# Two pairs of tiles of the first dense layer summed among the one-hot steps of a graph layer

**Profiler page.** The page is one execution under the profiler, slowest core; times in us unless marked ns, Lnnn a source line. Parts: engine busy times, 40 slices in busy tenths (PEclk is TensorE's granted clock), DMA queues, the critical chain, the costliest instruction groups (busy, mean ns, idle before and its releaser), DMA issues. The chain is left out here.

```text
span 3127.8 us, 51060 instructions
## 1 busy us (share of the span) xinstructions
PE 2570.3 (82%) x14238; PEld 1580.2 (51%) x14238; DVE 1929.9 (62%) x4802; ACT 1418.8 (45%) x3757; POOL 170.6 (5%) x160
## 2 busy tenths in 40 slices
PE   0776555758688888877699999999799999967997
PEld 0334333324344444433388888886344444444665
DVE  8788899799888889899932222222233333346555
ACT  0786456257566666676712222222112222244666
POOL 0000000000000000000000000000011111114000
PEclk9888788789899999999999999999899999988999
DMA  5000000012144243333464444443644444401000
GB/s 169 19 19 14 9 12 14 29 71 83 71 142 137 95 144 121 107 125 114 170 221 152 148 147 140 151 149 123 204 138 136 139 142 137 136 22 38 22 25 29
DMA packets 167919, 317.90 MB, mean 102 GB/s; under 512 B 30227, under 2 KB 139540, under 8 KB 167764
## 3 DMA queue, kind: packets, MB, share of 16 engines
q1 hardware_dynamic: 115860, 230.55, 23.3%
q10 hardware_dynamic: 51776, 85.24, 7.5%
q0 software_dynamic: 128, 0.26, 0.1%
HBM read 203.09 MB, written 112.92 MB: 101 GB/s over the span
## 5 line engine op out<-in xcount | busy, mean ns | idle before, releaser
L1132 PE MATMUL banks<-outer,ring 128*128 128x512 f16 x2450 | 543.9, 381 | 16.5 <-DMA outer<-table,heavy 8.9
L1129 PE MATMUL banks<-tabs,ring 128*128 128x257 f16 x2450 | 542.2, 274 | 8.0 <-DMA ring<-counts 8.0
L1130 PE MATMUL banks<-tabs,ring 128*128 128x256 f16 x2450 | 542.1, 273 | 0.0
L781 ACT ACTIVATE ring<-banks 128x512 f16<-128x512 f32 (+1 forms) x637 | 366.9, 576 | 359.8 <-POOLq L632 356.6
L1099 PE MATMUL banks<-ring 128*128 128x512 f16 x1102 | 334.7, 416 | 120.1 <-SPq L526 55.4
L1132 PEld LDWEIGHTS banks<-outer,ring 128*128 128x128 f16 x2450 | 239.3, 98 | 302.1 <-issue 22.4
L782 ACT ACTIVATE banks<-banks 128x512 f32<-128x512 f32 (+1 forms) x637 | 368.3, 578 | 0.0
L1736 DVE TENSOR_SCALAR ring<-val,outer 128x512 f16<-128x512 f16 x1102 | 316.1, 346 | 16.0 <-PE banks L1099 15.6
L1099 PEld LDWEIGHTS banks<-ring 128*128 128x128 f16 x1102 | 153.1, 146 | 278.3 <-issue 236.2
L1129 PEld LDWEIGHTS banks<-tabs,ring 128*128 128x128 f16 x2450 | 238.4, 97 | 40.9 <-issue 8.5
L1130 PEld LDWEIGHTS banks<-tabs,ring 128*128 128x128 f16 x2450 | 239.2, 98 | 29.4
(11 more groups left out here) (349 smaller groups left out, 3415.6 us busy)
## 6 DMA issues: line engine op xcount, KB each, us to landing
ring<-counts SPq DMA_DIRECT2D x98, 800.0 KB, 4.7
counts<-ring ACTq DMA_DIRECT2D x84, 896.0 KB, 3.9
ring<-counts SPq DMA_DIRECT2D x98, 768.0 KB, 4.1
outer<-in_fw SPq DMA_DIRECT2D x8, 1024.0 KB, 12.1
outer<-in_x SPq DMA_DIRECT2D x5, 1280.0 KB, 13.5
x_transposed<-xT SPq DMA_DIRECT2D x50, 128.0 KB, 1.7
outer<-in_x SPq DMA_DIRECT2D x25, 256.0 KB, 2.8
xT<-x_transposed SPq DMA_DIRECT2D x25, 256.0 KB, 2.8
```

Source lines behind the costliest of these rows:

```text
L781: act.activation(held[:, b, 0:q, c, :], cell_bank.rearrange("p (q r) -> p q r", r=P), ACT.Copy, scale=0.25).then_inc(s_cell, 1)
L1129: mm(o[:, 0:D + 1], a, xtab[l][:, cb, D:2 * D + 1], start=cb == 0, stop=False)
L1130: m = mm(o[:, 0:D], a, xtab[l][:, cb, 0:D], start=False, stop=cb == NT - 1)
L1132: m = mm(o, a, xtab[l][:, cb, 0:2 * D], start=cb == 0, stop=cb == NT - 1)
```

**Old kernel.**

| | us |
|---|---|
| median of three runs | 3129.34 (3128.06 to 3129.57) |
| the profiled execution's own time | 3129.49 |
| its span from the first to the last instruction | 3127.8 |
| steps on PE (L1099), first and last start | 590.0 and 1556.8 |
| first dense layer on PE (L1130), first and last start | 1565.4 and 2156.0 |
| mean granted TensorE clock | 0.941 |

**Reference program.**

```python
def _gnn_layer(x, row, col, W, b, g, beta):          # run twice, with W0 and W1
    neigh = x[col]
    agg = jax.ops.segment_sum(neigh, row, num_segments=n)
    deg = jnp.maximum(segment_sum(ones, row), 1.0)[:, None]
    h = (x + agg / deg) @ W.T + b
    ...                                              # layer norm with g and beta, then silu
x = x + gnn(xn, edges) + mix(xn)                     # mix: linear attention with instance norms
x = x + ffn(layernorm(x))                            # two of eight experts, chosen by a router
```

**Change tried.** Four things are done at once:

- `table0` and its stores move from groups 424 to 544 to groups 142 to 406, one pair at each eleventh group. The last piece moves from groups 481 to 504 to groups 424 to 447.
- In the last 90 groups of steps (456 to 546) PE also adds up the first four tiles of the first dense layer, one or two blocks behind each group's steps, in banks 4 to 7 (`ahead`): seven half tiles, 172 blocks. The eighth half (24 blocks) follows the last step. SP loads their slabs into `outer` at groups 452 to 546 (`slab_ahead`). The blocks of remainders of these four tiles are added in the layer.
- The dense layer starts with pair 2. DVE takes `z_tile` of the four tiles, `z_low`, `normal_h` and `outcome` of pair 0, and then goes on with `layer(2)`. The weights' maxima follow `layer(2)`, `layer(3)` and `layer(4)`, three each, and their loads stand ahead of the slabs of pairs 3, 4 and 5; `expert_maxima` and `expert_scales` move to pair 5. The hardware loop starts with pair 6.
- `hot_c` gets a third buffer, and DVE waits for the steps 16 back and not 8 back before it writes one.

```diff
-TABLE_AT = {424 + 5 * i: i for i in range(NP)}
-PIECE_AT = {PB[q] // 4 - 31: q for q in range(1, len(PB) - 1)}
+TABLE_AT = {142 + 11 * i: i for i in range(NP)}
+PIECE_AT = {PB[q] // 4 - (31 if q < len(PB) - 2 else 88): q for q in range(1, len(PB) - 1)}
...
-WLOAD_AT = {PB[-2] // 4 + 2 + 2 * n: n for n in range(3)}
+AHEAD_AT, AHEAD_END = 456, 546
+AHEAD = [(k, cb) for k in range(7) for cb in range(*((0, 25) if k % 2 == 0 else (25, 49)))]
...
+def ahead_group(m):
+    return AHEAD_AT + m * (AHEAD_END - AHEAD_AT) // len(AHEAD)
...
+SLAB_AT = {**{AHEAD_AT - 4 + k: k for k in range(4)}, **{AHEAD_LAST[k] + 2: 4 + k for k in range(4)}}
...
             sp.wait_ge(s_step, STEPS)
-            for p in range(3):
+            load_slabs(0, 2)
...
+            for p in range(3, 6):
+                for n in range((p - 3) * 3, (p - 2) * 3):
+                    weights_in(n)
                 load_slabs(0, p)
+                write_table(1, p - 3)
...
+            def ahead(k, cb):
...
+                if cb == k % 2 * HALF:
+                    pe.wait_ge(s_slab[0][k % 4], 16 * (k // 4 + 1) * (k % 2 + 1))
+                o, a = bank[4 + k // 2], slab_a[k % 4][:, cb % HALF, :]
+                mm(o[:, 0:D + 1], a, xtab[0][:, cb, D:2 * D + 1], start=cb == 0, stop=False, skip_group_check=True)
+                m = mm(o[:, 0:D], a, xtab[0][:, cb, 0:D], start=False, stop=False, skip_group_check=True)
...
+            for cb in range(HALF, HEAVY):
+                ahead(7, cb)
             pe.wait_ge(s_free, NBK + G)
...
+            dense(0, 2, 0, 0, 0)
+            pe.wait_ge(s_hrow[0], 16)
+            for t in range(4):
+                mm(bank[4 + t][:, 0:D + 1], rest_a[t], xtab[0][:, HEAVY, D:2 * D + 1], start=False, stop=False, skip_group_check=True)
+                mm(bank[4 + t][:, 0:D], rest_a[t], xtab[0][:, HEAVY, 0:D], start=False, stop=True, skip_group_check=True).then_inc(s_ahead, 1)
+            dense(0, 2, 0, 0, 1)
+            z_transposes(0, 0, 0)
+            dense(0, 2, 0, 1, 0)
+            pe.wait_ge(s_z[0], 4)
+            product(0, 0, 0)
+            z_transposes(0, 1, 1)
+            dense(0, 2, 0, 1, 1)
+            product(0, 1, 1)
+            for p in range(3, 6):
+                pair(0, p, p % 2)
+            middle(0, 3)
...
-                    if t >= 16:
-                        dve.wait_ge(s_step, t - 8)
+                    if t >= 24:
+                        dve.wait_ge(s_step, t - 16)
...
-            for n in range(6):
-                weights_max(n)
...
                 if l == 0:
-                    for n in range(6, 9):
-                        weights_max(n)
+                    z_tile(0, 1, 1, 0)
+                    z_tile(0, 1, 1, 1)
+                    z_low(0, 0, 0)
+                    normal_h(0, 0, 0)
+                    outcome(0, 0, 0)
+                    for p in range(2, 5):
+                        layer(p, p % 2)
+                        for n in range((p - 2) * 3, (p - 1) * 3):
+                            weights_max(n)
                     expert_maxima()
-                layer(1, 1)
+                    layer(5, 1)
                     expert_scales()
```

More of the change, by code:

```diff
@@ L105 @@
 WRITE_AT = {n + 2: p for n, p in TABLE_AT.items()}
-WLOAD_AT = {PB[-2] // 4 + 2 + 2 * n: n for n in range(3)}
+AHEAD_AT, AHEAD_END = 456, 546
+AHEAD = [(k, cb) for k in range(7) for cb in range(*((0, 25) if k % 2 == 0 else (25, 49)))]
+ROW0_STORES = NCB // CW
+def ahead_group(m):
+    return AHEAD_AT + m * (AHEAD_END - AHEAD_AT) // len(AHEAD)
+AHEAD_LAST = [max(ahead_group(m) for m, (k, cb) in enumerate(AHEAD) if k == n) for n in range(7)]
+SLAB_AT = {**{AHEAD_AT - 4 + k: k for k in range(4)}, **{AHEAD_LAST[k] + 2: 4 + k for k in range(4)}}
+assert len(SLAB_AT) == 8 and max(SLAB_AT) < STEPS // 4
 REST_AT = 200
@@ L250, in gps_layer @@
         xin = [outer[:, 10496 + n * 512:10496 + (n + 1) * 512] for n in range(2)]
-        hot_c = ringf[:, 0:1024].bitcast(F16).rearrange("p (b c k) -> p b c k", b=2, k=8)
+        hot_c = [v.bitcast(F16).rearrange("p (c k) -> p c k", k=8) for v in (ringf[:, 0:512], ringf[:, 512:1024], fvec[:, 0:512])]
         hot_r = [ringf[:, 1024 + n * 256:1280 + n * 256].bitcast(F16) for n in range(6)]
@@ L281, in gps_layer @@
         zeros = tabs[:, 11776:12288]
-        fw_part = [outer[:, n * 2048:(n + 1) * 2048] for n in range(6)]
+        fw_part = [outer[:, 6656 + n * 2048:6656 + (n + 1) * 2048] for n in range(3)]
         fw_max = small[:, 286:294]
@@ L304, in gps_layer @@
         slab = [ringf[:, n * 1600:(n + 1) * 1600].bitcast(F16).rearrange("p (c r) -> p c r", r=P) for n in range(4)]
+        slab_a = [outer[:, n * 1600:(n + 1) * 1600].bitcast(F16).rearrange("p (c r) -> p c r", r=P) for n in range(4)]
+        rest_a = [outer[:, 6400 + n * 64:6464 + n * 64].bitcast(F16) for n in range(4)]
         iota_b = small[:, 50:100]
@@ L405, in gps_layer @@
         s_pick, s_fw1, s_fw2, s_fvec = sem("experts_chosen"), sem("w1_in"), sem("w2_in"), sem("out_vectors_in")
-        s_wmax, s_wred, s_rowmax, s_scrow, s_scall = ([sem(f"weights{n}_in") for n in range(6)], sem("weights_reduced"), sem("maxima_in_rows"),
+        s_wmax, s_wred, s_rowmax, s_scrow, s_scall = ([sem(f"weights{n}_in") for n in range(3)], sem("weights_reduced"), sem("maxima_in_rows"),
                                                       sem("scales_in_row"), sem("scales_everywhere"))
@@ L502, in write_table, with slab_ahead @@
                              xtab[l][:, bass.ds(p * 2, 2), 0:2 * D]).then_inc(s_tab[l], 16)
+            def slab_ahead(k):
+                tile_of, h = k // 2, k % 2
+                if k == 0:
+                    sp.wait_ge(s_ready, len(PB) - 1)
+                    for n in range(2):
+                        sp.wait_ge(s_held[n], 16 * ((ROW0_STORES + 1 - n) // 2))
+                    sp.wait_ge(s_hcell, 16)
+                if k >= 4:
+                    sp.wait_ge(s_half[0], k - 3)
+                rows = slice(tile_of * P, (tile_of + 1) * P)
+                if h == 0:
+                    sp.dma_start(slab_a[k % 4].rearrange("p c r -> p (c r)"), slabs[rows, 0:HALF * P]).then_inc(s_slab[0][k % 4], 16)
+                else:
+                    sp.dma_start(slab_a[k % 4][:, 0:HALF - 1, :].rearrange("p c r -> p (c r)"),
+                                 slabs[rows, HALF * P:HEAVY * P]).then_inc(s_slab[0][k % 4], 16)
+                    sp.dma_start(rest_a[tile_of], rests[rows, :]).then_inc(s_slab[0][k % 4], 16)
             q = -1
             for n in range(NG):
-                if n in WLOAD_AT:
-                    weights_in(WLOAD_AT[n])
+                if n in SLAB_AT:
+                    slab_ahead(SLAB_AT[n])
                 if n in SPILL_AT:
@@ L550, in _ @@
             sp.wait_ge(s_step, STEPS)
-            for p in range(3):
-                load_slabs(0, p)
[L553 to L558, removed]
+            load_slabs(0, 2)
+            for n in range(2):
+                sp.wait_ge(s_spill[n], sum(k % 2 == n for k in range(NP)) * 16)
+            for p in range(3, 6):
+                for n in range((p - 3) * 3, (p - 2) * 3):
+                    weights_in(n)
+                load_slabs(0, p)
+                write_table(1, p - 3)
+            sp.dma_start(gab, ga.to_broadcast([P, D])).then_inc(s_fvec, 16)
+            sp.dma_start(beb, be.to_broadcast([P, D])).then_inc(s_fvec, 16)
+            with sp.Fori(6, NP - 1) as p:
                 load_slabs(0, p)
@@ L1115, in _ @@
                     weight_scales()
+                for m_ahead, (k, cb) in enumerate(AHEAD):
+                    if ahead_group(m_ahead) == n:
+                        ahead(k, cb)
                 for q_out in range(2):
@@ L1169, in pair @@
                 z_transposes(l, p - 1, 1 - b)
-                first = l == 0 and isinstance(p, int)
+                first = l == 0 and isinstance(p, int) and p == 5
                 if first:
+                    pe.wait_ge(s_hc[0], 4)
                     expert_maxima()
@@ L1177, in pair, with middle @@
                 dense(l, p, b, 1, 1)
-            def middle(l):
-                pair(l, 1, 1)
-                with pe.Fori(1, (NP - 1) // 2) as i:
+            def middle(l, first):
+                with pe.Fori(first, (NP - 1) // 2) as i:
                     for b in range(2):
                         pair(l, i * 2 + b, b)
[L1185 to L1194, removed]
+            dense(0, 2, 0, 0, 0)
[14 more added lines that the diff above has]
+            middle(0, 3)
             dense(0, NP - 1, 0, 0, 0)
@@ L1223, in _ @@
             pe.wait_ge(s_hc[0], NP)
-            middle(1)
+            pair(1, 1, 1)
+            middle(1, 1)
             def xf_transposes(p):
@@ L1844, in _ @@
                 if l == 0:
-                    for n in range(6, 9):
-                        weights_max(n)
+                    z_tile(0, 1, 1, 0)
[7 more added lines that the diff above has]
+                            weights_max(n)
```

(11 more changed lines are left out.)

45 lines of the change are left out of this document (26 added, 19 removed).

**Outcome.** The kernel now needs 1.7% less time.

The changed kernel takes 3078.06 us (median of four, 3077.32 to 3079.22) against 3129.3 us: a ratio of 0.9832 with a 95% interval of 0.9819 to 0.9844. That is 51 us less, where 41 were forecast; the range of 3065 to 3111 us holds it. The profiled execution took 3079.22 us, its span is 3077.5 us.

What follows compares the result with a forecast made beforehand. PE was taken to bound the dense layer, PE, ACT and DVE together the steps, DVE late in them. Dense layer -37, late steps -9 and middle steps +5 made -41 us on 3129.5: 3088.5 us, range 3065 to 3111.

Steps and rivals of the forecast that it cites:

- Blocks taken out of the dense layer: First dense layer on PE: four tiles of 49 blocks at 0.221 us leave it, 43.4 us less.
- The two stalls: Dense layer start: PE waits 4.5 us before the product of pair 1 and 1.9 us before that of pair 2.
- Low clock: Dense layer start: PE's slow clock costs 0.5 us after the 2.7 us gap and 2 us after the longer stall.
- Slab of pair 4: Dense layer: slab behind weights' parts, 0 us wait taken at 4.7 us a slab; 3.3 us wait at 12.1.
- Dense layer in all: First dense layer, all its terms together: -37.2 us, from -46 to -31.
- Steps, groups 142 to 406: Middle steps: table0's 30.7 us on DVE half hidden, 15 lost, third hot_c buffer gives back 10; +5, bounds 0 and +18.
- Steps, the last 90 groups: Late steps without table0, with columns on PE: two full row groups at 69 us each; -9 us, bounds -18 and +10.
- One sign of mine: Late steps: DVE idle again in the last two full row groups, each 68 to 71 us long.
- The sum: Whole kernel: -37 - 9 + 5 = -41 us, 3088.5 us.
- the first, 3069: More is gained: table0 disappears in middle waits, chain covered; dense -43, steps -17, 3069 us; 22 in 100.
- the second and third: Late steps: half of the columns' 38 us lengthens them, 3108, 15 in 100; all of it, 3126, 4 in 100.
- the fourth: Slower: granted clock falls during steps and columns, none hidden, 62 us against 41, 3150 us; 3 in 100.

Runs made afterwards that it cites:

- e6: Changed kernel with z_low of pair 1 ahead of outcome of pair 0 on DVE and zT of pair 1 right behind h_rows of pair 0: 3069.1 us.
- e8: Changed kernel with pair 1's z_low and zT early, pair 4's slabs ahead of the weights, one large maximum fewer behind pair 2: 3066.1 us.
- e2: Changed kernel with 158 of the 172 blocks summed among the steps left out, waits and slab loads kept: 3075.6 us.
- e10: e8 with out_product dealt out one matmul to a group over six groups: 3044.3 us, ratio 0.9726 to the kernel before.
- e7: Changed kernel with the four slab halves of pair 4 issued ahead of parts 4 to 6 of the experts' weights: 3074.4 us.
- e4: Kernel before with only table0 and the last piece moved to their new groups: 3116.1 us, ratio 0.9960.
- e1: Changed kernel with two hot_c buffers and the old wait, all else kept: 3081.0 us.
- e3: Kernel before with only the third hot_c buffer and its later wait: 3125.6 us, ratio 0.9986.
- e5: Kernel before with the four fp32 matmuls of 128 rows per pair left out of out_product: 3097.3 us in one execution.
- e9: Kernel before with the six matmuls of out_product dealt out one to a group over six groups: 3098.7 us, ratio 0.9901.
- e11: Changed kernel with every one of the 172 blocks among the steps added twice: 3097.2 us in one execution.

**Why the prediction held, and which terms were off.**

- *Blocks taken out of the dense layer* (-43.4 us): right, as the pace and the stage's sum show. The eighth half filled the gap as reckoned: 2.27 us of idle against 2.7, and 1.73 to 2.62 in the other runs that have it.
- *The two stalls* (4.5 and 1.9 us): 4.53 and 1.38. That the first is the chain of pair 0, e6 shows; that the second hangs on the maxima is borne out by e8 alone, where other things changed too.
- *Low clock*: I took 0.5 and 2. The clock stayed up after the gap of 2.27 us and fell after that of 4.53, busy time by stretch in the changed kernel:

```profile
1579.30:1582.70 3.40, 3.24 (x14) 2.04 (x15) 0.11 (x1) 0.00 (x0) 0.00 (x0) 0.50 0.07 23
```

  3.4 us at half pace cost 1.7. That the first cost nothing is this execution's luck: behind 2.40, 2.44 and 2.62 us at the same place e2, e8 and e10 show half the clock, which cost e8 about 1.7 us.
- *Slab of pair 4* (0, bound 3.3 us): 2.54. SP issued it where I had put it, 17.0 us behind the product of pair 1, and PE could start 11.1 us later:

```profile
1599.73 1.06 SPq L573 DMA_DIRECT2D ring<-counts  x1
```

  So the row of 12.1 us was the nearer one, not the 4.7 that I chose; with the slab ahead of the parts (e7) the wait is gone. The Trainium skill ("Trainium Kernel Development and Optimization", Key Constraints) has the transfers of all queues run on the same 16 DMA engines and interleave. The trace agrees in so far as the slab took 11.1 us behind three parts of 1 MB; in what order the engines took them, all issued by SP, no row here shows.
- *Dense layer in all*: -37.2 forecast, -35.9 measured. The terms as measured add up to that: -43.4 - 2.7 + 0 + 4.53 + 1.38 + 1.7 + 2.54.
- *Steps, groups 142 to 406* (+5): 448.7 to 453.5, that is +4.8, and e4 gives the same. The number was right by luck, since both its parts were too large. Moved alone (e4), `table0` cost 4.8 us, not 15: DVE works 24.3 us more in these row groups, and its waits for the steps fall from 51.1 to 30.3 us. The third buffer brought 0.9 us here and 2.9 alone (e1, e3), not 10: I had counted the waits before `hot_c` as room and overlooked that `hot_r` holds DVE at the same depth, the steps 8 back.
- *Steps, the last 90 groups* (-9): the 11th to 13th row group gave 19.3 us. This is the step that was mis-sized, in the words "I put the two full row groups at 69 us each": they took 64.3 and 62.7. The seventh row group wasn't the bound from below that I made of it, since fp32 lumps held it up (e5, e9), and 0.27 us between steps overstates PE's need (e11). One sign of mine failed with it: DVE hardly idles there, it is busy for 61.9 of 64.3 and 60.9 of 62.7 us, with less to do. The 10th gave another 1.2 us (1.2 in e4 too) and the first three 1.6 (1.6 in e3, the third buffer alone).
- *The sum*: -41 us forecast, -51 measured. The range held because the dense layer, -37 of the -41, was sound in its terms; what came beyond the forecast came from the late steps.
- *The rivals*: the first, 3069, had the steps at -17, as they came out, but counted on a covered chain. The columns lengthened nothing (e2), so the second and third fall, and the clock in the late row groups was 1.00, which is against the fourth. In the 12th row group PE is busy for 61.0 of 62.7 us, and yet neither leaving the columns out nor having them changes its length. The Trainium skill ("Perfetto Trace Analysis", Identifying the Most-Contended Engine) says that the matmul's busy share "is not a good measure of how close you are to roofline". The trace agrees, with 61.0 of 62.7 us that do not set the length.

**What to carry to other kernels.**

Side work that comes in lumps on one engine can hold up its partner, though it would fit as a sum: before a stretch is taken as a lower bound for another, ask which work beside it the other won't have. Here 1.6 us of fp32 in one go cost 5 us a row group, and dealt out nothing that the sum of six shows. Work put ahead into idle slots of the bound's partner was free here in small portions: 1.9 blocks of 0.22 us a group cost nothing, and twice as many filled PE. Before a buffer is added, look for the next one of the same depth: the wait may only move there. When two items of a pipeline start at once, walk through every engine's program in its new order: the second item's short step behind the first item's long chain was the largest loss of this change.

**What the runs showed of the hardware.**

Between 2.1 and 2.6 us the length of PE's idle time does not by itself tell whether its clock falls. The granted clock stayed at 1.00 behind 2.14 us (e7), 2.27 and 2.54 (both in the changed kernel); it was at 0.50 for some 3.4 us behind 2.08 (e11), 2.40 (e2), 2.44 (e8), 2.51 (e6), 2.53 (e1) and 2.62 us (e10), and for 3.4 us behind 4.53 in the changed kernel. After the 8.01 us before, it was low for 10.2 us of the record, 5.5 of them with work. A slab of 0.8 MB issued behind three transfers of 1 MB was there after 11.1 us, where the median is 4.7. And the fp32 matmuls of the six row groups cost nothing that their sum shows once they came one to a group (418.8 us with all of them, 419.1 with two thirds left out).
